# Attention tiles of one head, and a new order of the work, in a six-layer local-attention kernel

**Profiler page.** The page is one execution under the profiler, slowest core; times in us unless marked ns, Lnnn a source line. Parts: engine busy times, 40 slices in busy tenths (PEclk is TensorE's granted clock), DMA queues, the critical chain, the costliest instruction groups (busy, mean ns, idle before and its releaser), DMA issues. The chain is left out here.

```text
span 283.5 us, 7475 instructions; the slowest of 8 cores (280.9 to 283.5 us)
## 1 busy us (share of the span) xinstructions
PE 245.3 (87%) x2575; PEld 172.7 (61%) x2598; DVE 216.6 (76%) x562; ACT 194.5 (69%) x355; POOL 163.8 (58%) x182
## 2 busy tenths in 40 slices
PE   3669896999899899899899899899999989997664
PEld 2235563757767666676667567566566567666453
DVE  3478893698798797897897897897897886888513
ACT  4046858759758858768769768769678678588333
POOL 8367464467467558558558468467467466475000
PEclk9968998999999999999999999999999999999995
DMA  5961570691600793501892402853305505105000
GB/s 134 233 185 36 128 224 0 149 295 61 142 12 2 167 255 101 136 2 36 205 246 65 109 0 60 251 197 78 74 2 118 165 3 120 30 3 138 6 0 9
DMA packets 14293, 29.62 MB, mean 104 GB/s; under 512 B 2864, under 2 KB 5040, under 8 KB 14256
## 3 DMA queue, kind: packets, MB, share of 16 engines
q1 hardware_dynamic: 13392, 28.65, 39.1%
q10 hardware_dynamic: 864, 0.49, 0.6%
HBM read 17.20 MB, written 0.13 MB: 61 GB/s over the span
## 5 line engine op out<-in xcount | busy, mean ns | idle before, releaser
L933 PE MATMUL proj<-wqkv,x_attn 128*128 128x512 f32 x144 | 80.7, 645 | 8.9 <-ACT sq L486 4.3
L410 POOL TENSOR_TENSOR rcos<-rcos,rsin 128x512 f32<-128x512 f32 x24 | 30.4, 1269 | 34.3 <-DVE rcos L689 34.3
L486 ACT ACTIVATE sq<-proj 128x512 f32<-128x512 f32 x48 | 28.6, 597 | 29.1 <-PE proj L933 13.8
L916 PE MATMUL turn<-ident,qkr 128*128 128x128 f32 x192 | 30.2, 280 | 9.0 <-POOL qkr L417 6.7
L433 POOL TENSOR_TENSOR rcos<-rcos,rsin 128x512 f32<-128x512 f32 x24 | 30.5, 1270 | 10.9 <-DVE rcos L689 10.9
L426 POOL TENSOR_TENSOR rsin<-q_raw,tables 128x512 f32<-128x512 f32 x24 | 30.5, 1270 | 9.5 <-ACT q_raw L493 9.5
L417 POOL TENSOR_TENSOR qkr<-rcos,rnorm 128x512 f32<-128x512 f32 x24 | 25.0, 1042 | 17.9 <-issue 15.8
L675 DVE TENSOR_REDUCE ssum<-sq 128x16 f32<-128x1024 f32 x24 | 29.3, 1220 | 4.9 <-ACT sq L486 4.6
L689 DVE TENSOR_TENSOR rcos<-proj,tables 128x512 f32<-128x512 f32 x48 | 32.7, 681 | 0.4 <-ACT q_raw L493 0.4
L933 PEld LDWEIGHTS proj<-wqkv,x_attn 128*128 128x128 f32 x144 | 22.5, 197 | 16.8 <-issue 15.1
L516 ACT ACTIVATE k<-turn 64x512 f32<-64x512 f32 x48 | 28.3, 590 | 5.8 <-PE turn L916 5.2
(11 more groups left out here) (111 smaller groups left out, 444.1 us busy)
## 6 DMA issues: line engine op xcount, KB each, us to landing
v<-vn SPq DMA_DIRECT2D x72, 128.0 KB, 2.4
wqkv<-in_Wqkv_dram SPq DMA_DIRECT2D x11, 768.0 KB, 9.0
wo<-in_Wo_dram SPq DMA_DIRECT2D x6, 512.0 KB, 4.2
v<-vn SPq DMA_DIRECT2D x36, 64.0 KB, 2.0
w<-in_W_dram SPq DMA_DIRECT2D x6, 342.0 KB, 5.2
w<-in_W_dram SPq DMA_DIRECT2D x6, 192.0 KB, 6.7
wqkv<-in_Wqkv_dram SPq DMA_DIRECT2D x3, 256.0 KB, 9.0
rotary<-in_rotary_dram ACTq DMA_DIRECT2D x1, 256.0 KB, 4.3
```

The lines of the kernel that those rows point to most:

```text
L410: nc.gpsimd.tensor_tensor(rcos[:, h, K], rcos[:, h, K], rsin[:, h, K], ALU.add).then_inc(k_added[h], 1)
L486: nc.scalar.activation(sq[:, h, i], proj_bank[i][:, :], ACT.Square).then_inc(squared[i][h], 1)
L916: return nc.tensor.transpose(out, in_, ident[:, :])
L933: nc.tensor.matmul(proj_bank[h if i == V else i][:, :], x_attn[:, tokens(u)], wqkv[:, layer(u) % 2, h, i], start=True, stop=True).then_inc ...
```

**Timings so far.**

- time, median of 3 runs: 287.04 us (286.8 to 288.36)
- the profiled execution's time: 285.39 us
- its span, slowest core (8 cores: 280.9 to 283.5): 283.5 us
- TensorE busy: 245.3 us, 87%
- VectorE busy: 216.6 us, 76%
- ScalarE busy: 194.5 us, 69%
- GpSimd busy: 163.8 us, 58%
- granted TensorE clock, by core: 0.969 to 0.986

**Task.**

```python
# x: (8, 256, 128) float32; DIM 128, DEPTH 6, HEADS 16, DIM_HEAD 64, WINDOW 32
xn = layernorm(x)
y = xn
for i in range(6):
    y = attn_layer(shift_tokens(y), Wqkv[i], q_scale[i], k_scale[i], Wo[i]) + y
    y = ffn_layer(shift_tokens(y), ln_g[i], ln_b[i], W1[i], b1[i], W2[i], b2[i]) + y
return x + small_attention(xn) + y      # small_attention: 16 blocks of 16 tokens

def attn_layer(x, Wqkv, qs, ksc, Wo):
    q, k, v = split(x @ Wqkv)                       # 16 heads of 64
    q, k = l2norm(q) * qs, l2norm(k) * ksc
    q = q * cos * scale + rotate_half(q) * sin * scale
    k = k * cos / scale + rotate_half(k) * sin / scale
    # windows of 32 queries see their own window and the one before, masked
    return softmax(8 * q @ k.T + mask) @ v @ Wo

def ffn_layer(x, g, bln, W1, b1, W2, b2):
    a, gate = split((layernorm(x) * g + bln) @ W1 + b1)
    return a * gelu(gate) @ W2 + b2
```

**Modification.**

- Score and mix matmuls work on one head (64 rows, 64 columns) and not on a pair (128 rows, 128 columns). The two heads of a pair write to two PSUM banks, `attn_banks[:, 0]` and `[:, 1]`; the scores have one half of each bank and the mixes the other. `k2` becomes `kT` and `v2` loses its zero halves, so that the zeroing goes away and a key copy is one instruction and not two.
- The sums of the softmax are taken on VectorE from the probabilities (as before), in the new column order.
- On VectorE instead of GpSimd: `add_queries` and `add_keys` of chunk 1, `norm_keys` of chunk 0. On ScalarE instead of VectorE: `scale_channels`.
- The weights of the next layer are loaded in pieces (K, Q, V of each chunk, halves of `wo`, `w1`, `w2`), each piece after a step of the unit.
- Prologue: the centring matrix is computed from the identity matrix, the first tables and weights are loaded in another order, and matmuls without a use (`keep_busy`) stand between the first steps.
- All engines have a new order of steps. The second score now stands at the end of TensorE's list, and VectorE has a list with one more stage.

```diff
-        k2 = sb("k2", [P, 2, 2, 2, TILES * PAIRS * 2, WINDOW])
+        kT = sb("kT", [P, 2, 2, TILES * PAIRS * 2, WINDOW])
...
-        v2 = sb("v2", [P, WINDOWS, 2, 2, HALF // 2])
+        v2 = sb("v2", [P, WINDOWS, 2, HALF // 2])
...
-        score_bank, mix_bank, ffn_bank, stat_bank = (bank(n) for n in ("score", "mix", "ffn", "stats"))
+        attn_banks = ctx.enter_context(nc.psum_tensor("attn", [P, 2, 512], F32))
+        ffn_bank, stat_bank = bank("ffn"), bank("stats")
...
-            def load_wqkv(l, h):
-
-                if l == 0 and h == 0:
...
+            def load_wqkv(l, i, h):
+
+                at_least(sp, proj_done[i][h], (l - 1) * TILES)
+                sp.dma_start(wqkv[:, l % 2, h, i], wqkv_d[l, h][:, i]).then_inc(loaded_wqkv[l % 2][i][h], 16)
+
...
+            for h in range(2):
+                for i, v in enumerate((ks_d, qs_d)):
+                    sp.dma_start(wqkv[:, 0, h, i], wqkv_d[0, h][:, i]).then_inc(loaded_wqkv[0][i][h], 16)
+                    if h == 0:
+                        sp.dma_start(scales[:, i, 0:1], v[0:1].partition_broadcast(P)).then_inc(loaded_rotary[i], 16)
+                        sp.dma_start(rotary[:, i], rotary_d[:, i]).then_inc(loaded_rotary[i], 16)
...
+                if l + 1 < DEPTH:
+                    if t == 0:
+                        load_wqkv(l + 1, K, 0)
+                        sp.wait_ge(scored[0], u + 1)
+                        load_wqkv(l + 1, Q, 0)
+                        sp.wait_ge(probs_ready[0], u + 1)
+                        load_wqkv(l + 1, K, 1)
+                        sp.wait_ge(pT_ready[0], u + 1)
+                        load_wqkv(l + 1, Q, 1)
+                        sp.wait_ge(mixed[0], u + 1)
...
-            for s in range(UNITS + 2):
-                layer_tables(s - 2)
-                rotate_queries(s - 1, 0)
-                add_queries(s - 1, 0)
-                norm_keys(s - 1, 0)
-                rotate_queries(s - 1, 1)
-                norm_queries(s - 1, 0)
-                inverse_root(s - 2)
-                add_queries(s - 1, 1)
-                norm_queries(s - 1, 1)
-                add_keys(s - 1, 1)
-                norm_keys(s - 1, 1)
+            for s in range(UNITS + 1):
+                layer_tables(s - 1)
                 add_keys(s, 0)
+                rotate_queries(s, 0)
+                add_queries(s, 0)
+                norm_queries(s, 0)
+                rotate_queries(s, 1)
+                inverse_root(s - 1)
+                norm_queries(s, 1)
+                norm_keys(s, 1)
...
-                    act.wait_ge(k2_zeroed[h], 1)
-                    for par in range(2):
-                        rows = slice(par * DIM_HEAD, (par + 1) * DIM_HEAD)
-                        nc.scalar.activation(
-                            by_window(k2[rows, h, par])[:, t * 2 * PAIRS:(t + 1) * 2 * PAIRS],
-                            turn_bank[0][rows, :].rearrange("p (n o k) -> p n o k", o=2, k=WINDOW),
-                            COPY).then_inc(k2_ready[h], 1)
+                    nc.scalar.activation(by_window(kT[:, h])[:, t * 2 * PAIRS:(t + 1) * 2 * PAIRS],
+                                         turn_bank[0][:, :].rearrange("p (n o k) -> p n o k", o=2, k=WINDOW),
...
+            def scale_channels(u):
+                if live(u):
+                    act.wait_ge(centred, u + 1)
+                    if u == 0:
+                        act.wait_ge(loaded_vectors, 16)
+                    wait_unit_before(act, xnT_ready, u)
...
+            act.dma_start(ident[:, :], identity_d).then_inc(loaded_ident, 16)
+            act.wait_ge(zeroed, 1)
+            nc.scalar.activation(unused[:, 0:1], minus_half[:, 0:1], ACT.Exp).then_inc(tables_warm, 1)
...
+            def norm_keys(u, h):
+                if live(u):
...
+                    nc.vector.tensor_tensor(heads(qkr[:, h, K]), heads(rcos[:, h, K]),
+                                            by_head(of_one(rnorm[:, h], K)), ALU.mult).then_inc(k_ready[h], 1)
...
+            for s in range(UNITS + 2):
+                if s == 2:
+                    first_added()
+                normalise(s - 2, 0)
+                sum_squares(s - 1, 0)
+                rotate_cos(s - 1, 0, Q)
+                reciprocals(s - 2, 1)
+                inverse_norms(s - 1, 0, (0,))
+                normalise(s - 2, 1)
+                rotate_sin(s - 1, 1)
+                inverse_norms(s - 1, 0, (1, 2, 3, 4))
+                rotate_cos(s - 1, 1, K)
+                inverse_norms(s - 1, 0, (5, 6, 7))
+                rotate_cos(s - 1, 1, Q)
+                add_attention(s - 2)
+                sum_squares(s - 1, 1)
+                variance_eps(s - 2)
+                norm_keys(s - 1, 0)
+                inverse_norms(s - 1, 1, (0, 1, 2))
+                normalise_channels(s - 2)
+                inverse_norms(s - 1, 1, (3, 4))
+                add_queries(s - 1, 1)
+                inverse_norms(s - 1, 1, (5, 6, 7))
+                add_keys(s - 1, 1)
+                add_folded(s - 2, 1)
+                add_folded(s - 2, 0)
+                gated(s - 2, 0)
+                gated(s - 2, 1)
+                gated(s - 2, 2)
+                if s == 1:
...
                     first_probs()
                 denominators(s - 1, 0)
-                rotate_sin(s, 0)
-                rotate_cos(s, 0, K)
+                add_ffn(s - 2)
                 reciprocals(s - 1, 0)
                 peaks(s - 1, 1)
                 below_peak(s - 1, 1)
...
                 for p in range(PAIRS):
-                    for w in range(TWIN):
-                        rows = slice(w * WINDOW, (w + 1) * WINDOW)
-                        last = nc.tensor.matmul(score_bank[rows, p * P:(p + 1) * P], qT[:, h, p, rows],
-                                                window_keys(t, w, h, p),
-                                                start=False, stop=True, skip_group_check=True)
+                    for e in range(2):
+                        for w in range(TWIN):
+                            rows = slice(w * WINDOW, (w + 1) * WINDOW)
+                            last = nc.tensor.matmul(attn_banks[rows, e, p * DIM_HEAD:(p + 1) * DIM_HEAD],
+                                                    qT[head_rows(e), h, p, rows], window_keys(t, w, h, p)[head_rows(e)],
+                                                    start=False, stop=True, skip_group_check=True)
                 last.then_inc(scored[h], 1)
...
-                                                start=True, stop=True, skip_group_check=True)
+                    at = HALF // 2 + p * DIM_HEAD
+                    for e in range(2):
+                        for w in range(TWIN):
+                            rows = slice(w * WINDOW, (w + 1) * WINDOW)
+                            last = nc.tensor.matmul(attn_banks[rows, e, at:at + DIM_HEAD], pT[head_rows(e), h, p, rows],
+                                                    v2[head_rows(e), t * TWIN + w, h, p * DIM_HEAD:(p + 1) * DIM_HEAD],
+                                                    start=True, stop=True, skip_group_check=True)
...
+            def keep_busy(n, columns):
+
+                for _ in range(n):
+                    nc.tensor.matmul(turn_bank[1][:, 0:columns], mean[:, 0:1].broadcast_to([P, P]),
+                                     mean[:, 0:1].broadcast_to([P, columns]), start=True, stop=True)
+
+            pe.wait_ge(mean_set, 1)
+            keep_busy(3, 2 * P)
             pe.wait_ge(loaded_x, 16)
...
             for s in range(UNITS + 2):
-                score(s - 2, 1)
                 project(s - 1, 0, Q, (s - 2, 1, V))
                 if s == 2:
                     first_mix()
-                mix(s - 2, 0)
-                if s > 1:
-                    mask(s - 1, 0)
+                mix(s - 2, 0, (s - 2, 1, PROBS))
                 turn_probs(s - 2, 1, (s - 2, 0, PROBS))
+                if s == 1:
+                    keep_busy(2, HALF)
                 project(s - 1, 1, K, (s - 1, 0, K))
-                mix(s - 2, 1)
+                mix(s - 2, 1, (s - 2, 0, MIXED))
                 turn_mixed(s - 2, 0, (s - 2, 1, PROBS))
+                if s == 1:
+                    keep_busy(1, HALF)
                 project(s - 1, 1, Q, (s - 1, 0, Q))
                 turn_mixed(s - 2, 1, (s - 2, 0, MIXED))
                 project_out(s - 2, 0)
                 project_out(s - 2, 1)
                 if s == 1:
                     first_project()
+                if s == 1:
+                    keep_busy(1, HALF)
                 project(s - 1, 0, V, (s - 1, 1, K))
                 centre(s - 2)
-                turn_keys(s - 1, 0, (s - 2, 1, K))
+                if s == 1:
+                    keep_busy(1, 2 * P)
+                turn_queries(s - 1, 0, (s - 2, 1, K))
                 variance(s - 2)
+                if s > 1:
+                    mask(s - 1, 0, (s - 2, 1, MIXED))
                 project(s - 1, 1, V, (s - 1, 1, Q))
                 spread_root(s - 2)
```

(64 more changed lines are left out.)

212 lines of the change are left out of this document (92 added, 120 removed).

**Predicted.** TensorE was taken to bound each 20.54 us unit, with VectorE the pacer after the change. The sum was 287 - 10 (12 units) - 4 (start) = 273 us, stated as 274 us, range 260 to 291.

**Outcome.** Slower: a run takes 1.5% more time than it did.

The changed kernel takes 292.0 us (median of 8 runs, 289.13 to 298.61), the kernel before 287.39 us. The ratio is 1.0149, 95% interval 1.011 to 1.0187: slower by 1.5%, which is little but clear of the noise, where 274 us had been forecast. (The 298.61 us and one run of before at 306.91 us come from executions in which one die had a lower granted clock; the ratio leaves them out.)

The account below looks back on a forecast made before the run.

Parts of the forecast that it names:

- TensorE sets the pace: Steady stretch: TensorE is busy 19.22 of a unit's 20.54 us, against 17.32 for VectorE, so its work counts first.
- A burst falls from 1.08 to 0.54 us, since eight matmuls overlap in place of four: Score and mix bursts on TensorE: four a unit, freeing 2.2 us and leaving TensorE 17.0 us.
- VectorE takes on 1.8 us, becomes the pacer at 19.1 us, and a unit takes 19.7: Steady units: VectorE 17.3 + 2.1 - 0.3 = 19.1 us; with 0.6 us of waits, 0.8 us less over 12 units.
- The work brought to VectorE only adds to its load: Unstated assumption for VectorE in each unit: moved additions and key norm counted only as busy time, 2.1 us more.
- The strongest way to the other side: instructions, not columns, limit a burst: TensorE bursts: 64 instructions at 34 ns take 2.16 us, a unit gains 4.3 us, kernel 335 us; slower had chance 0.19.
- milder case: TensorE bursts: each of the 64 instructions costs 20 ns, kernel about 285 us, no real change; same had chance 0.06.
- The prologue gives back 4 us: Kernel start: loads in order of need, no zeroing and filler matmuls cut a 1.65 us load wait and low clock.

**Why the prediction was wrong.**

The main cause of the measured outcome is the number of instructions on TensorE. The one-head tiles take 64 score or mix instructions for a burst and not 32. TensorE's instruction stream then comes in 33 fetches of 16 KB and not 21, and where a fetch meets the weight loads, TensorE can stand still, most often in the midst of a burst. Put back to 32 instructions over pairs of heads, with the rest of the change kept (a kernel that mixes the two heads), it took 284.65 us, 0.995 of the kernel before, where the change as made took 1.0149 of it. And the old kernel with nothing changed but 64 half-width instructions in place of 32 went to 1.0406. A second cause is nearly as large: a small addition that came late on VectorE. With it left out and the 64 instructions kept, the kernel took 0.998 of before; the intervals of 0.998 (0.9941 to 1.0019) and 0.995 (0.9908 to 0.9991) overlap. And of what the 32 instructions gave back, 3.2 us for the mean core lie at the end of the kernel, where TensorE's clock falls later with them; why it does is open.

Point by point. A period is the time from one unit's output projection to the next; in the changed kernel short and long ones alternate, since a layer has two units.

- *TensorE sets the pace.* Right, before and after: it is busy 19.22 of 20.54 us in a unit before, and 18.78 of 19.97 us in a short period after.
- *A burst falls from 1.08 to 0.54 us, since eight matmuls overlap in place of four.* This term was mis-sized: it measured 0.86 us. The forecast scaled columns only. The 64 instructions with half the columns again still took 0.76 us, about 9 ns for each, so their number, each with its weight load, limits the burst. It gave back 4 x 0.22 = 0.9 us a unit and not 2.2.
- *VectorE takes on 1.8 us, becomes the pacer at 19.1 us, and a unit takes 19.7.* Wrong: VectorE was busy 17.8 to 18.4 us and TensorE remained in front of it. The moved operations took 0.68 to 0.69 us each, as forecast, but in a period with the gate bias addition VectorE rose from 17.32 to 18.37 us only; where the rest of the forecast 19.1 went was not followed up. The short period, 19.97 us at its best and 20.16 in the mean, comes near the forecast of 19.7 from other terms, but only every second unit has it. The forecast took 7.2 us off the nine periods after the first; the mean core took 2.2 us more for them.
- *The work brought to VectorE only adds to its load.* This was the step's hidden assumption, and it failed. It also adds to its order: once a layer the 0.15 us addition that completes the gate bias stands behind two additions of 0.68 us, GELU on ScalarE waits 1.44 us, its query copy is late, and TensorE's transposes wait 0.93 us. Those periods are 20.97 us or more. With that addition left out, the changed kernel took 0.998 of before; with 32 instructions over pairs of heads as well, 0.9844, at 20.44 us in seven steady periods and 20.66 in the next.
- *The strongest way to the other side: instructions, not columns, limit a burst.* The right quantity with the wrong mechanism and size. It put 34 ns on each instruction and 335 us on the kernel. Its milder case, 20 ns each, was put at 285 us, but by the same sum it gives 287 + 10 - 4 = 293 us (64 x 20 ns is 0.20 us more than 1.08, four times a unit). That this lies near the measured 292 is chance: each instruction takes 9 to 10 ns inside a burst, and the bursts became shorter. The cost is in the fetches, which had no term. A fetch that is late stops one core for 0.5 to 2.3 us, at different times on different cores, and the slowest core sets the time: the difference between the fastest and the slowest core went from 3.7 to 7.2 us. With no weights reloaded, and all the instructions kept, the gaps nearly vanished (3 and not 17 on eight cores) and the kernel took 285.2 us, 0.9943 of before. So the forecast gave this side a price that hid the cheaper and likelier form of it.
- *The prologue gives back 4 us.* The size was about right: the first output projection starts 2.0 us sooner, and the first unit period is 2.9 us shorter. On core 4 the granted clock from 15 to 25 us is 1.00 where it had been 0.64 and 0.67 on the slowest core before. There it also fell to 0.53 from 47 to 50 us, in the first period, and after it did not. Which of the new loads, the dropped zeroing and the filler matmuls gave this was not tested.
- *The end* was not in the forecast at all. TensorE's clock falls to the half level at 260 to 266 us and not at 273 to 282; the last period, and the stretch from the last output projection to TensorE's last group, take 1.8 and 2.1 us more. This is not an effect of the gaps: with no weights reloaded and 3 gaps left, the two still took 21.8 and 10.6 us. With the 32 instructions over pairs of heads they took 20.9 and 8.6 us, against 20.3 and 8.6 before. But it is not bound to one-head tiles either: with the 32 instructions and no bias addition, three of the eight cores had 22.4 to 22.9 and 10.7 us. Why the clock falls sooner was not tested and stays open; the trace shows only that TensorE was less busy in the 5 us before (2.64 against 3.05 us).

For the mean core the stretches add up to -2.0 - 2.9 - 2.3 + 4.5 + 1.8 + 2.1 = +1.2 us (1.1 from the unrounded sums) in the profiled execution. Over the other executions the mean core is 2.7 us longer and the slowest core 4.7 us, near the measured 4.3 us or 1.5%.

**What to carry to other kernels.**

Count instructions as well as busy time before cutting a matmul into smaller tiles: here 64 instructions for the work of 32 brought gaps in the instruction stream, and cost more than the halved columns gave (292.0 us, against 284.65 with 32). When work moves to another engine, ask what small operation then stands behind it and who waits for that one. And where the slowest of several cores sets the time, look at each core: a stall of 1 to 2 us at random costs the slowest core more than the mean.

**What the runs showed of the hardware.**

- TensorE can stop within a burst with no semaphore before it. All 60 gaps over 0.5 us that the profile put down to issue in four kernels once the units ran (17 in the changed kernel, 18 without its gate bias addition, 22 in the kernel before with its bursts split into 64, 3 in the changed kernel without reloads of weights) ended 1.08 to 1.59 us after a 16 KB packet of the instruction queue had landed.
- In the changed kernel the DMA engines were busy with other queues for 0.88 of the 1 us around the start of the packet before a gap, and for 0.49 around the others (medians). As one gap of 2.32 us ended, the granted clock stood at 0.50 for 3.4 us.
- One-head matmuls of 64 rows, 32 queries and 64 columns, in two PSUM banks, follow each other at about 10 ns; with 32 columns at 9 ns. Over 128 rows with 64 columns, 64 of them take 1.10 us and 32 take 0.65 us, about 14 ns from one to the next.
- With 32 instructions over pairs of heads and no bias addition the clock fell to 0.50 at 257 to 259 us on three cores, and on two others only at 273 to 276 us: 10.7 against 7.8 us for the last stretch.
